# GpSimd's order in a block, and x0's rows copied per block of 32, in a one-core DLRM tower

## The chip, the cores and the metric

The kernel runs on one core of one Trainium2 chip. The metric is the device time of one launch in microseconds, the median of several executions. All traces are of single profiled executions.

## The reference

39 embedding tables are looked up for 1024 samples, which gives `e` of shape [1024, 39, 16]. A CIN (three layers) follows, then a small MLP:

```
e  = stack([tbl_f[ids[:, f]] for f in range(39)], axis=1)
Xi = e
for W, b in layers:                                  # 3 layers of 128 maps
    Xi  = einsum('hjk,bjd,bkd->bhd', W, e, Xi) + b   # j: 39 fields, k: 39 or 128 maps
    res.append(Xi.sum(axis=2))
h = concatenate([*res, dense_ctx], axis=1)           # 384 + 16
h = relu(h @ W_top1 + b_top1);  h = relu(h @ W_top2 + b_top2)
y = h @ W_top3
```

## The kernel before

The 1024 samples are cut into 8 groups of 128, and a group into 4 blocks of 32 samples (`blk` 0 to 3, `n` or `m` 0 to 31 over all groups). A block has 32 x 16 = 512 columns. Five engines run programs of their own, ordered by hand and tied by semaphores. A block is a loop over 20 steps `s`; each engine places its smaller jobs behind given steps.

**TensorE.** In each step of block n `layer1` makes two banks of products of the second layer (three matmuls each, L687, L688, L691), into five PSUM banks in turn. Behind steps 3, 5, ..., 15 stands one of seven chunks of the first layer for the next block (`layer0`, L667 to L670); behind step 2 the next block's x0 is turned (`turn_x0t`, L655); behind steps 7 and 17 stands `sum_pairs` of the block before (L701). In blk 1, `z2`, `top1` and `top2` of the group before come in as well (L710 to L731). In blk 1 and 2 the next group's gathered rows are turned by `spread_x0` (L645, four rounds of four transposes, into the shared bank `ps_misc`), here behind steps 11 and 14 of each.

**VectorE and ScalarE.** Both multiply the banks of layer 1 by x0 (`add_terms` L589, `multiply` L454). For the next block's first layer VectorE multiplies rows of x0 with shifted rows of x0 (`product`, L553), ScalarE rounds the product (`high`, L417), VectorE takes the rest (`low`, L561). Product 0 of block n + 2 stands behind step 19 of block n; behind step 2c - 1 stand low c - 1 and product c of block n + 1; low 6 stands behind step 13. `split_x1`, `sum_x1` (L566, L574) stand behind step 17. ScalarE's `store_x1` (L429) stands behind step 16, once a block: store_x1 of block m marks step 16 of block m - 1, and the intervals between these marks are the block times used below. ScalarE also stores the turned rows (`store_x0`, L407).

**SyncE (the SP queue).** x0 of a group holds three copies of the 39 rows. `copy_x0` makes copies two and three by DMA (L222) once all four rounds are stored; in the kernel before it copies a whole group (2048 columns) at once, and in the first group the first block apart. It stands where the first shifted rows of a group are due, and these (`load_shifted`, L234, three DMAs for a product, five products ahead) wait for it.

**GpSimd.** It gathers rows two groups ahead (L287, ten a block, spread over the block by `fetch`), and it sums what ScalarE multiplied. For the block's two halves p = 0 and 1: `fold` (L300, two accumulating DMAs), `add_five` twice (L308), `add_two` (L313 x2), `add_total` (L321 x2), `add_last` (L327 x2). `sum_pairs` of TensorE and some writes of ScalarE wait for `add_last`. `spread_blocks` (L342) makes the right-hand side of `sum_pairs`. `behind_product(m, c)` and `behind_low(m, c)` hold GpSimd until that product or low is done.

Of the kernel before, what the change touches and what calls it, by code (L numbers as in the profile page):

```python
# [15 lines left out]
NF = 39  # L16
# [4 lines left out]
GROUPS = B // GROUP  # L21
# [30 lines left out]
SLOTS = 5  # L52
# [2 lines left out]
LOW_AT = {2 * c + 1: c for c in range(CHUNKS0)}  # L55
HIGH_AT = {2 * c: c for c in range(CHUNKS0)}
LAYER0_AT = {2 * c + 3: c for c in range(CHUNKS0)}
Z2_AT = {i: range(13 * i, 13 * i + 13) for i in range(3)}


# [12 lines left out]
def build(nc, t):  # L73
    ctx = ExitStack()
    with ctx:
# [6 lines left out]
        def sem(name):  # L82
            return ctx.enter_context(nc.semaphore(name))
# [64 lines left out]
        s_bsum = sem("bias_sums_ready")  # L148
        s_spread = sem("rows_turned")
        s_x0 = sem("x0_turned_rows_stored")  # L150
        s_x0first = sem("first_x0_copies_loaded")
        s_x0full = sem("x0_copies_loaded")
        s_shifted = [sem(f"x0_shifted{i}_loaded") for i in range(SLOTS)]
        s_turned = sem("x0_t_turned")
        s_x0t = sem("x0_t_ready")
# [60 lines left out]

        @block.sync
        def _(sp):
            def copy_x0(g, cols, s):
                sp.wait_ge(s_x0, ROUNDS * (g + 1))  # L220
                for i in range(1, 3):
                    sp.dma_start(x0[g % 2][i * NF:(i + 1) * NF, cols], x0[g % 2][0:NF, cols]).then_inc(s, 16)  # L222

            def load_shifted(k):
                m, c = divmod(k, CHUNKS0)
                g, blk = divmod(m, BLOCKS)
                if k == 0:
                    sp.wait_ge(s_x0first, 32)
                elif blk == (g == 0) and c == 0:
                    sp.wait_ge(s_x0full, 32 * (g + 1))  # L230
                if k >= SLOTS:
                    sp.wait_ge(s_prods, k - SLOTS + 1)
                for i, s in enumerate(shifts0(c)):
                    sp.dma_start(x0_shifted[i * NF:(i + 1) * NF, k % SLOTS, :],  # L234
                                 x0[g % 2][s:s + NF, blk * COLS:(blk + 1) * COLS]).then_inc(s_shifted[k % SLOTS], 16)

            sp.dma_start(ids[:, 0, :], t["ids"][0:GROUP, :]).then_inc(s_ids0, 16)
            sp.dma_start(w0_raw, t["w0"]).then_inc(s_w0, 16)
            sp.dma_start(w0_mirror, t["w0_mirror"]).then_inc(s_w0, 16)
            sp.dma_start(ident[:], t["ident"]).then_inc(s_const, 16)  # L240
            sp.dma_start(own[:], t["own_row"]).then_inc(s_const, 16)
            sp.dma_start(bias0[:], t["b0"]).then_inc(s_const, 16)
            sp.dma_start(bias1[:], t["b1"].to_broadcast([P, H])).then_inc(s_const, 16)
            sp.dma_start(bias2[:], t["b2"]).then_inc(s_const, 16)
            sp.dma_start(w1_raw[:, 0:NF, :], t["w1"]).then_inc(s_w1, 16)
            sp.dma_start(ids[:, 1:GROUPS, :],
                         t["ids"][GROUP:B, :].rearrange("(g p) f -> p g f", p=P)).then_inc(s_ids, 16)
            sp.dma_start(w2[:], t["w2"]).then_inc(s_top_w, 16)
            sp.dma_start(wt1[:], t["wt1"]).then_inc(s_top_w, 16)
            sp.dma_start(wt2[:], t["wt2"]).then_inc(s_top_w, 16)  # L250
            sp.dma_start(wt3[:], t["wt3"]).then_inc(s_top_w, 16)
            sp.dma_start(bt1[:], t["bt1"]).then_inc(s_top_w, 16)
            sp.dma_start(bt2[:], t["bt2"]).then_inc(s_top_w, 16)
            sp.wait_ge(s_zeroed, 2)
            sp.dma_start(wt1_dense[0:D, :], t["wt1_dense"]).then_inc(s_top_w, 16)
            copy_x0(0, slice(0, COLS), s_x0first)
            for k in range(SLOTS):
                load_shifted(k)
            copy_x0(0, slice(COLS, GCOLS), s_x0full)
            for k in range(SLOTS, CHUNKS0 + SLOTS):  # L260
                load_shifted(k)
            for n in range(NB):
                g, blk = divmod(n, BLOCKS)
                for i in range(CHUNKS0):
                    k = CHUNKS0 * (n + 1) + SLOTS + i
                    if k % (CHUNKS0 * BLOCKS) == 0 and k < CHUNKS0 * NB:
                        copy_x0(k // (CHUNKS0 * BLOCKS), slice(0, GCOLS), s_x0full)
                    if k < CHUNKS0 * NB:
                        load_shifted(k)
                if blk == BLOCKS - 1:  # L270
                    if g:
                        sp.wait_ge(s_h1, g)
                    sp.dma_start(dense[0:D, :], t["dense"][:, g * GROUP:(g + 1) * GROUP]).then_inc(s_dense, 16)
                if blk == BLOCKS - 1 and g:
                    sp.wait_ge(s_yout, g)
                    sp.dma_start(t["y"][:, (g - 1) * GROUP:g * GROUP], y[:]).then_inc(s_stored, 16)
            sp.wait_ge(s_yout, GROUPS)
            sp.dma_start(t["y"][:, B - GROUP:B], y[:]).then_inc(s_stored, 16)
            sp.wait_ge(s_stored, 16 * GROUPS)

        @block.gpsimd
        def _(pool):
# [66 lines left out]
            for i in range(BLOCKS - 1):  # L349
                gather(1, FETCH[i])  # L350
            pool.wait_ge(s_own, 1)
            spread_blocks(0)
            for n in range(NB):
                if n:
                    fold(n - 1, 1)
                    spread_blocks(n)
                    behind_product(n + 1, 1)
                    add_total(n - 1, 0)
                    fetch(n, slice(0, 1))
                    behind_product(n + 1, 2)  # L360
                    add_last(n - 1, 0)
                    fetch(n, slice(1, 2))
                    behind_product(n + 1, 3)
                    add_five(n - 1, 1, 0)
                    fetch(n, slice(2, 3))
                    behind_product(n + 1, 4)
                    add_five(n - 1, 1, 1)
                    fetch(n, slice(3, 4))
                    behind_product(n + 1, 5)
                    add_two(n - 1, 1)  # L370
                    fetch(n, slice(4, 5))
                else:
                    fetch(n, slice(0, 5))
                fold(n, 0)
                if n:
                    behind_product(n + 1, 6)
                    add_total(n - 1, 1)
                    fetch(n, slice(5, 6))
                    behind_low(n + 1, 6)
                    add_last(n - 1, 1)  # L380
                    fetch(n, slice(6, 8))
                else:
                    fetch(n, slice(5, 8))
                add_five(n, 0, 0)
                fetch(n, slice(8, 9))
                add_five(n, 0, 1)
                fetch(n, slice(9, None))
                behind_product(n + 2, 0)
                add_two(n, 0)
            fold(NB - 1, 1)  # L390
            add_total(NB - 1, 0)
            add_last(NB - 1, 0)
# [7 lines left out]
        def _(act):  # L400
# [105 lines left out]
            for n in range(NB):  # L506
# [3 lines left out]
                for s in range(STEPS):  # L510
# [6 lines left out]
                        store_pair_sums(n - 1, s // 10)  # L517
                    if s == 3 and more:
                        store_x0t(n + 1)
                    if s in (12, 15) and blk in (1, 2) and g + 1 < GROUPS:  # L520
                        store_x0(g + 1, 2 * (blk - 1) + s // 15)
                    if s == 16 and more:
                        store_x1(n + 1)
                    if s == 6 and blk == 3:
# [111 lines left out]
        def _(pe):  # L636
# [9 lines left out]
                ins.then_inc(s_spread, 1)  # L646

            def turn_x0t(m):
                if m == 0:
                    pe.wait_ge(s_x0first, 32)  # L650
                else:
                    pe.wait_ge(s_x0full, 32 * (m // BLOCKS + 1))
                for i in range(TILES):
                    col = m % BLOCKS * COLS + i * P
                    ins = pe.transpose(ps_misc[:, i * ROWS0:(i + 1) * ROWS0], x0[m // BLOCKS % 2][:, col:col + P],  # L655
                                       ident[0:ROWS0, 0:ROWS0])
                ins.then_inc(s_turned, 1)
# [103 lines left out]
            for n in range(NB):  # L761
# [5 lines left out]
                for s in range(STEPS):  # L767
# [9 lines left out]
                    if s == 7 and n:  # L777
                        if more:
                            pe.wait_ge(s_x0t, n + 2)
                        if blk == 1 and g:  # L780
                            pe.wait_ge(s_z2out, g)
                        if blk == 2 and g:
                            pe.wait_ge(s_yout, g)
                        sum_pairs(n - 1, 0)
                    if s in (11, 14) and turning:
                        pe.wait_ge(s_p2out, 2 * pair_count(n - 1, 0))
                        spread_x0(g + 1, 2 * blk - 2 + s // 14)
                    if s == 17 and n:
                        if turning:
                            pe.wait_ge(s_x0, ROUNDS * (g + 1) + 2 * blk)  # L790
                        if blk == 1 and g:
                            pe.wait_ge(s_h2out, 2 * g)
                        sum_pairs(n - 1, 1)
# [74 lines left out]
```

## Time and profile before

| what | value |
|---|---|
| median of 3 runs | 1409.91 us (1409.39 to 1413.51) |
| the profiled execution | 1410.0 us, its span 1408.2 us |
| TensorE busy | 1301.3 us (92% of the span), mean granted clock 0.966 |
| VectorE, ScalarE, GpSimd busy | 1043.6, 947.4, 932.7 us |

The span leaves 1.8 us of that execution's time outside. Matmuls are pipelined, so busy time of TensorE is not peak use.

### The profile page before, as it was taken

The page shows a single profiled execution, that of the slowest core. Times are in us where ns is not written, and L with a number is a line of the kernel's source. Part 1 is how long each engine was busy: PE and PEld are TensorE (multiplying, and loading weights), DVE is VectorE, ACT ScalarE, POOL GpSimd, SP SyncE. Part 2 cuts the span into 40 slices and gives each one's busy share as a digit, 9 for nine tenths or more (in the row PEclk, how much of TensorE's full clock was granted, in tenths as well). Part 3 has the DMA queues.
Part 4 walks back from the last instruction along what each step waited for, and adds up shares of the span by engine and source line. Part 5 has one row for each costly group of instructions (what it writes and reads, how often), then busy time and mean ns, then how long its engine had stood idle before and what let it go on. Part 6 is the DMA issues. An engine that isn't in the chain of part 4 may idle for free.

```text
span 1408.2 us, 22746 instructions
## 1 busy us (share of the span) xinstructions
PE 1301.3 (92%) x6420; PEld 1050.4 (75%) x6420; DVE 1043.6 (74%) x2952; ACT 947.4 (67%) x3093; POOL 932.7 (66%) x988
## 2 busy tenths in 40 slices
PE   4179999999999998999999998999999998999996
PEld 3157777787778877788787877788777887788776
DVE  2059878868796787967888687967889678886970
ACT  1047777757676776767777586767767677776881
POOL 7775877957687676856779576866777444543462
PEclk9589999999999999999999999999999999999999
DMA  6145545552665356545556436653565345554431
GB/s 220 20 109 119 119 99 125 121 114 56 141 136 110 75 107 143 123 86 102 108 115 133 106 66 136 129 108 76 106 147 121 82 101 111 129 119 94 85 78 38
DMA packets 66105, 151.84 MB, mean 108 GB/s; under 512 B 17788, under 2 KB 23172, under 8 KB 65178
## 3 DMA queue, kind: packets, MB, share of 16 engines
q0 software_dynamic: 28416, 86.47, 32.9%
q1 hardware_dynamic: 37564, 63.93, 16.0%
q8 instruction: 51, 0.84, 0.2%
q14 instruction: 74, 0.61, 0.1%
HBM read 10.22 MB, written 0.00 MB: 7 GB/s over the span
## 4 chain that ended last, share of the span: by engine, by line
PE 73%; DVE 7%; DMA 6%; ACT 5%; POOL 3%; SPq 3%; issue 3%; DVEq 0%; POOLq 0%
PE part L687 17%; PE part L691 16%; PE part L688 16%; PE ps_top L710 5%; PE ps_x L670 4%; DMA x<-x 3%; ACT terms L454 3%; DVE terms L589 3%; PE ps_x L667 3%; PE ps_x L668 3%; POOL gathered L287 3%; DVE prods_lo L561 3%; PE ps_misc L701 3%; SPq L234 2%; DMA x_shifted<-x 2%
## 5 line engine op out<-in xcount | busy, mean ns | idle before, releaser
L454 ACT ACTIVATE terms<-part,x_t 128x128 f32<-128x128 f32 x2560 | 698.5, 400 | 257.0 <-PE part L691 247.1
L589 DVE SCALAR_TENSOR_TENSOR terms<-part,x_t,terms 128x128 f32<-128x128 f32 x2304 | 639.5, 341 | 148.2 <-PE part L691 142.3
L687 PE MATMUL part<-w_hi,x_hi 128*128 128x512 f32 (+1 forms) x1280 | 520.4, 407 | 20.9 <-DVE terms L589 20.4
L691 PE MATMUL part<-w_hi,x_lo 128*128 128x512 f32 (+1 forms) x1280 | 503.3, 393 | 0.0
L688 PE MATMUL part<-w_lo,x_hi 128*128 128x512 f32 (+1 forms) x1280 | 503.2, 393 | 0.0
L287 POOL DMA_INDIRECT gathered<-in_tbl,ids x312 | 323.5, 1037 | 65.3 <-issue 41.3
L687 PEld LDWEIGHTS part<-w_hi,x_hi 128*128 128x128 f32 x1280 | 244.8, 191 | 87.7 <-DVE terms L589 39.5
L691 PEld LDWEIGHTS part<-w_hi,x_lo 128*128 128x128 f32 x1280 | 244.3, 191 | 52.0 <-DVE x_lo L566 0.3
L308 POOL TENSOR_TENSOR terms<-terms 128x640 f32<-128x640 f32 x128 | 201.9, 1578 | 116.5 <-DVE prods L553 84.5
L688 PEld LDWEIGHTS part<-w_lo,x_hi 128*128 128x128 f32 x1280 | 245.2, 192 | 45.3
L553 DVE TENSOR_TENSOR prods<-x_shifted,x 117x512 f32<-117x512 f32 (+1 forms) x224 | 165.4, 738 | 86.7 <-DMA x_shifted<-x 86.6
L417 ACT ACTIVATE prods_hi<-prods 117x512 fp32r<-117x512 f32 (+1 forms) x224 | 150.7, 673 | 97.7 <-DVE prods L553 94.8
L561 DVE TENSOR_TENSOR prods_lo<-prods,prods_hi 117x512 fp32r<-117x512 f32 (+1 forms) x224 | 198.2, 885 | 0.2 <-ACT prods_hi L417 0.2
L313 POOL TENSOR_TENSOR terms<-terms 128x256 f32<-128x256 f32 x128 | 93.2, 750 | 109.4 <-DVE prods L553 102.8
L321 POOL TENSOR_TENSOR terms<-terms 128x256 f32<-128x256 f32 x128 | 111.2, 1023 | 72.7 <-DVE prods L553 72.7
L300 POOL DMA_DIRECT2D terms<-terms x128 | 120.2, 1107 | 11.3 <-ACT terms L454 10.5
L670 PE MATMUL ps_x<-prods_lo,w_hi 117*128 117x512 f32 (+1 forms) x224 | 94.2, 421 | 22.3 <-DVE prods_lo L561 22.3
L327 POOL TENSOR_TENSOR terms<-terms 128x128 f32<-128x128 f32 x128 | 59.5, 497 | 78.1 <-DVE prods L553 64.3
L589 DVE SCALAR_TENSOR_TENSOR terms<-part,x_t,bias 128x128 f32<-128x128 f32 x128 | 43.6, 348 | 77.0 <-PE part L691 75.1
L667 PE MATMUL ps_x<-prods_hi,w_hi 117*128 117x512 f32 (+1 forms) x224 | 90.9, 406 | 4.9 <-ACT prods_hi L417 4.9
L668 PE MATMUL ps_x<-prods_hi,w_lo 117*128 117x512 f32 (+1 forms) x224 | 90.3, 403 | 0.0
L710 PEld LDWEIGHTS ps_top<-pair_sums,w 128*128 128x128 f32 x624 | 71.9, 192 | 7.3 <-ACT pair_sums L436 6.7
(55 smaller groups left out, 924.2 us busy)
## 6 DMA issues: line engine op xcount, KB each, us to landing
terms<-terms POOLq DMA_DIRECT2D x128, 640.0 KB, 5.9
x_shifted<-x SPq DMA_DIRECT2D x640, 78.0 KB
gathered<-in_tbl,ids POOLq DMA_INDIRECT x312
x<-x SPq DMA_DIRECT2D x14, 312.0 KB
pair_sums<-in_w SPq DMA_DIRECT2D x1, 2496.0 KB, 9.6
w<-in_w SPq DMA_DIRECT2D x1, 2496.0 KB, 16.0
wt<-in_wt SPq DMA_DIRECT2D x1, 768.0 KB, 17.2
wt<-in_wt SPq DMA_DIRECT2D x1, 512.0 KB, 13.0
```

What stands on the lines that cost most here:

```text
L287: pool.indirect_dma_start(out=gathered[g % 2][:, f, :], out_offset=None, in_=t[f"tbl_{f}"], in_offset=bass.IndirectOffsetOnAxis(ap=ids[:, ...
L308: pool.tensor_tensor(x[:, 0:5, :], x[:, 0:5, :], x[:, 5:10, :], ALU.add).then_inc(s_tree, 1)
L417: act.activation(prods_hi[k % 2][0:r, :], prods[k % 2][0:r, :], ACT.Copy).then_inc(s_high, 1)
L454: ins = act.activation(terms[p][q][:, unit(i), :], part[:, k * H:(k + 1) * H], ACT.Copy, scale=x0_t[n % 2][:, 2 * p + q, j:j + 1])
L553: dve.tensor_tensor(prods[k % 2][0:r, :], x0_shifted[0:r, k % SLOTS, :], x0[g % 2][0:r, blk * COLS:(blk + 1) * COLS], ALU.mult).then_inc(s ...
L561: dve.tensor_tensor(prods_lo[k % 2][0:r, :], prods[k % 2][0:r, :], prods_hi[k % 2][0:r, :].bitcast(F32), ALU.subtract).then_inc(s_low, 1)
L589: dve.scalar_tensor_tensor(out=total, in0=parts[group_of(n, p, c, q) % PARTS][:, k * H:(k + 1) * H], scalar=x0_t[n % 2][:, 2 * p + q, j:j ...
L670: pe.matmul(ps_x1[:], w0_hi[0:r, c, :], prods_lo[k % 2][0:r, :], start=False, stop=(c == CHUNKS0 - 1)).then_inc(s_l0, 1)
L687: pe.matmul(out, hi, w1_hi[:, f, :], start=True, stop=False)
L688: pe.matmul(out, hi, w1_lo[:, f, :], start=False, stop=False)
L691: pe.matmul(out, lo, w1_hi[:, f, :], start=False, stop=True).then_inc(s_part, 1)
L710: ins = pe.matmul(ps_top[:, 0:GROUP], w2[:, j, :], pair_sums[:, j, :], start=(j == 0), stop=(j == NF - 1))
```

## The change

GpSimd's order in a block is written anew: `fold(n - 1, 1)` now stands behind product 0 of the next block, `fold(n, 0)` right behind product 5, `add_two(n - 1, 1)` behind product 6, and `add_total` and `add_last` of that half behind low 6. `spread_blocks(n)` moves from the start of the block to behind them, followed by one gather, `add_five(n, 0)` twice and `add_two(n, 0)`, and the last gathers. The gathers in between are regrouped.

SyncE copies x0 per block of 32 samples (512 columns), with two semaphores in turn: the first block of a group when its first shifted rows are due, the next ones a block apart. TensorE turns the next group's rows behind steps 11 and 14 of blk 1 as before, and behind steps 4 and 11 of blk 2 in place of 11 and 14; ScalarE stores them one step later; waits on them move along.

```diff
+SPREAD_AT = ({}, {11: 0, 14: 1}, {4: 2, 11: 3}, {})
...
-            def copy_x0(g, cols, s):
+            def copy_x0(m):
+                g, blk = divmod(m, BLOCKS)
                 sp.wait_ge(s_x0, ROUNDS * (g + 1))
+                cols = slice(blk * COLS, (blk + 1) * COLS)
                 for i in range(1, 3):
-                    sp.dma_start(x0[g % 2][i * NF:(i + 1) * NF, cols], x0[g % 2][0:NF, cols]).then_inc(s, 16)
+                    sp.dma_start(x0[g % 2][i * NF:(i + 1) * NF, cols], x0[g % 2][0:NF, cols]).then_inc(s_x0full[m % 2], 16)
...
-            copy_x0(0, slice(0, COLS), s_x0first)
-            for k in range(SLOTS):
+            copy_x0(0)
+            for k in range(CHUNKS0 + SLOTS):
+                if k == SLOTS:
+                    copy_x0(1)
                 load_shifted(k)
-            copy_x0(0, slice(COLS, GCOLS), s_x0full)
-            for k in range(SLOTS, CHUNKS0 + SLOTS):
-                load_shifted(k)
+            copy_x0(2)
             for n in range(NB):
...
                     if k % (CHUNKS0 * BLOCKS) == 0 and k < CHUNKS0 * NB:
-                        copy_x0(k // (CHUNKS0 * BLOCKS), slice(0, GCOLS), s_x0full)
+                        copy_x0(k // CHUNKS0)
                     if k < CHUNKS0 * NB:
                         load_shifted(k)
+                    if i == CHUNKS0 - 1 and n + 3 < NB and (n + 3) % BLOCKS:
+                        copy_x0(n + 3)
...
-            spread_blocks(0)
             for n in range(NB):
                 if n:
+                    behind_product(n + 1, 0)
                     fold(n - 1, 1)
-                    spread_blocks(n)
                     behind_product(n + 1, 1)
                     add_total(n - 1, 0)
                     fetch(n, slice(0, 1))
                     behind_product(n + 1, 2)
                     add_last(n - 1, 0)
-                    fetch(n, slice(1, 2))
+                    fetch(n, slice(1, 3))
                     behind_product(n + 1, 3)
                     add_five(n - 1, 1, 0)
-                    fetch(n, slice(2, 3))
+                    fetch(n, slice(3, 4))
                     behind_product(n + 1, 4)
                     add_five(n - 1, 1, 1)
-                    fetch(n, slice(3, 4))
+                    fetch(n, slice(4, 5))
                     behind_product(n + 1, 5)
+                    fold(n, 0)
+                    fetch(n, slice(5, 6))
+                    behind_product(n + 1, 6)
                     add_two(n - 1, 1)
-                    fetch(n, slice(4, 5))
+                    fetch(n, slice(6, 7))
+                    behind_low(n + 1, 6)
+                    add_total(n - 1, 1)
+                    add_last(n - 1, 1)
                 else:
                     fetch(n, slice(0, 5))
-                fold(n, 0)
-                if n:
-                    behind_product(n + 1, 6)
-                    add_total(n - 1, 1)
-                    fetch(n, slice(5, 6))
-                    behind_low(n + 1, 6)
-                    add_last(n - 1, 1)
-                    fetch(n, slice(6, 8))
-                else:
-                    fetch(n, slice(5, 8))
+                    fold(n, 0)
+                    fetch(n, slice(5, 7))
+                spread_blocks(n)
+                fetch(n, slice(7, 8))
                 add_five(n, 0, 0)
-                fetch(n, slice(8, 9))
                 add_five(n, 0, 1)
-                fetch(n, slice(9, None))
-                behind_product(n + 2, 0)
                 add_two(n, 0)
+                fetch(n, slice(8, None))
...
-                    if s in (12, 15) and blk in (1, 2) and g + 1 < GROUPS:
-                        store_x0(g + 1, 2 * (blk - 1) + s // 15)
+                    if s - 1 in SPREAD_AT[blk] and g + 1 < GROUPS:
+                        store_x0(g + 1, SPREAD_AT[blk][s - 1])
...
+                        if turning and blk == 2:
+                            pe.wait_ge(s_x0, ROUNDS * (g + 1) + 3)
...
-                    if s in (11, 14) and turning:
-                        pe.wait_ge(s_p2out, 2 * pair_count(n - 1, 0))
-                        spread_x0(g + 1, 2 * blk - 2 + s // 14)
+                    if s in SPREAD_AT[blk] and turning:
+                        if s == 4:
+                            pe.wait_ge(s_x0t, n + 2)
+                        else:
+                            pe.wait_ge(s_p2out, 2 * pair_count(n - 1, 0))
+                        spread_x0(g + 1, SPREAD_AT[blk][s])
                     if s == 17 and n:
-                        if turning:
-                            pe.wait_ge(s_x0, ROUNDS * (g + 1) + 2 * blk)
+                        if turning and blk == 1:
+                            pe.wait_ge(s_x0, ROUNDS * (g + 1) + 2)
```

## Rows read from the trace of the kernel before

**Rows 1.** Stretches between marks, group 2: length, busy (count) by engine, granted clock, DMA.
```profile
436.27:486.63 50.36, 49.92 (x298) 42.53 (x297) 31.14 (x92) 31.17 (x105) 31.54 (x34) 1.00 0.43 92
486.63:523.14 36.51, 36.35 (x176) 28.76 (x175) 32.34 (x92) 29.16 (x98) 27.15 (x30) 1.00 0.47 94
523.14:563.98 40.84, 37.26 (x164) 29.29 (x163) 33.05 (x92) 28.68 (x96) 27.94 (x32) 0.92 0.60 135
563.98:600.38 36.40, 34.79 (x164) 27.64 (x163) 33.50 (x92) 28.17 (x95) 29.59 (x32) 1.00 0.60 126
```

**Rows 2.** Same view, sum over the seven pairs of stretches around a group's start.
```profile
sum 538.27, PE 505.05 PEld 398.37 DVE 464.98 ACT 398.57 POOL 387.20; mean PE 72.15 PEld 56.91 DVE 66.43 ACT 56.94 POOL 55.31
```

**Rows 3.** Stretches of the first group and of the last starts, as rows 1.
```profile
122.92:159.39 36.47, 35.07 (x164) 27.58 (x162) 32.75 (x92) 28.23 (x94) 25.12 (x28) 1.00 0.55 117
...
1219.63:1255.22 35.59, 34.78 (x164) 27.64 (x163) 32.30 (x92) 28.19 (x95) 18.41 (x21) 1.00 0.59 128
```

**Rows 4.** Chain of work around one start of a group: start us, us, what.
```profile
519.85 0.74 SPq L222
520.63 6.78 DMA x<-x
527.43 0.75 SPq L234
534.05 3.17 DVE prods_lo L561
```

**Rows 5.** Timeline of VectorE, with the idle time before in brackets.
```profile
513.77 0.68 DVE L561 TENSOR_TENSOR prods_lo<-prods,prods_hi 117x512 fp32r<-117x512 f32 x1
517.69 0.68 DVE L561 TENSOR_TENSOR prods_lo<-prods,prods_hi 78x512 fp32r<-78x512 f32 x1
531.37 0.69 DVE L553 TENSOR_TENSOR prods<-x_shifted,x 117x512 f32<-117x512 f32 x1 [3.30 <-DMA x_shifted<-x]
572.15 1.54 DVE L561 TENSOR_TENSOR prods_lo<-prods,prods_hi 117x512 fp32r<-117x512 f32 x1
573.61 2.46 DVE L553 TENSOR_TENSOR prods<-x_shifted,x 117x512 f32<-117x512 f32 x1
```

**Rows 6.** Stretch of the half clock, columns as in rows 1.
```profile
533.93:541.27 7.34, 5.83 (x14) 4.15 (x15) 7.15 (x13) 3.43 (x13) 5.32 (x7) 0.56 0.95 195
```

**Rows 7.** Timeline of GpSimd.
```profile
513.66 1.95 POOL L300 DMA_DIRECT2D terms<-terms  x2
518.45 0.88 POOL L327 TENSOR_TENSOR terms<-terms 128x128 f32<-128x128 f32 x2
573.53 1.98 POOL L342 TENSOR_TENSOR x_blocks<-x_t,own_part 128x640 f32<-128x640 f32 x1
```

**Rows 8.** Timeline of TensorE, two places.
```profile
497.40 0.51 PE L670 MATMUL ps_x<-prods_lo,w_hi 117*128 117x512 f32 x1 [0.16 <-DVE prods_lo L561]
577.93 0.50 PE L687 MATMUL part<-w_hi,x_hi 128*128 128x512 f32 x1 [1.61 <-DVE terms L589]
```

**Rows 9.** Timeline of ScalarE before that start.
```profile
498.52 0.28 ACT L423 ACTIVATE x_t<-ps_misc 128x156 f32<-128x156 f32 x1
516.25 0.60 ACT L407 ACTIVATE x<-ps_misc 39x512 f32<-39x512 f32 x1
```

**Rows 10.** Chain at the start of the program, first block's copy.
```profile
63.48 2.50 DMA x<-x
```

**Rows 11.** The page's costliest groups: busy, mean ns | idle before, releaser.
```profile
L287 POOL DMA_INDIRECT gathered<-in_tbl,ids x312 | 323.5, 1037 | 65.3 <-issue 41.3
L308 POOL TENSOR_TENSOR terms<-terms 128x640 f32<-128x640 f32 x128 | 201.9, 1578 | 116.5 <-DVE prods L553 84.5
L313 POOL TENSOR_TENSOR terms<-terms 128x256 f32<-128x256 f32 x128 | 93.2, 750 | 109.4 <-DVE prods L553 102.8
```

**Rows 12.** Timeline of ScalarE, the multiply that needs `add_last`, and the mark.
```profile
521.12 2.17 ACT L454 ACTIVATE terms<-part,x_t 128x128 f32<-128x128 f32 x8 [1.31 <-PE part L691]
523.14 0.74 ACT L429 ACTIVATE x_hi<-ps_x,bias 128x512 fp32r<-128x512 f32 x1
```

More of the change, by code:

```diff
@@ L150, in build @@
         s_x0 = sem("x0_turned_rows_stored")
-        s_x0first = sem("first_x0_copies_loaded")
-        s_x0full = sem("x0_copies_loaded")
+        s_x0full = [sem(f"x0_copies{i}_loaded") for i in range(2)]
         s_shifted = [sem(f"x0_shifted{i}_loaded") for i in range(SLOTS)]
@@ L226, in load_shifted @@
                 g, blk = divmod(m, BLOCKS)
[L227 to L230, printed above, removed]
+                if c == 0:
+                    sp.wait_ge(s_x0full[m % 2], 32 * (m // 2 + 1))
                 if k >= SLOTS:
@@ L648, in turn_x0t @@
             def turn_x0t(m):
[L649 to L652, printed above, removed]
+                pe.wait_ge(s_x0full[m % 2], 32 * (m // 2 + 1))
                 for i in range(TILES):
```

## The prediction

> **What bounds the kernel now.** I read the page first (TensorE busy in 92% of the span), then cut the span at ScalarE's mark of each block and asked for busy time by stretch. In a group without trouble TensorE fills the stretch: 49.92 of 50.36 us in the one that holds z2 and the top layers, 36.35 of 36.51 in the next [rows 1]. The reader is to see that no order of the other engines can shorten these two by more than 0.2 to 0.4 us. The two stretches around the start of the next group are different: they have the same or less work for TensorE (164 matmuls against 176), yet take 40.84 and 36.40 us [rows 1]. All seven such pairs together take 538.27 us [rows 2], 76.9 on average. What TensorE needs for such a stretch is seen where it ran at full clock: 34.78 us [rows 3], so 69.6 for a pair. Seven pairs thus hold 538.27 - 7 x 69.56 = 51.4 us that TensorE doesn't need; this is nearly all that the change can touch.
>
> Then the chain of waits, to see what ends the loss. At one start the copy of x0's rows is issued at 519.85, takes 6.78 us in flight, only then come the shifted rows (issued from 527.43 on), and product 0 starts at 531.37 [rows 4, 5], with VectorE idle for 3.30 us [rows 5]. Then low 0 takes 3.17 us in place of 0.68 [rows 4, 5]. TensorE waits, and when it works again its granted clock is 0.56 over 7.34 us [rows 6], near its lower level (1.2 of 2.4 GHz): 14 matmuls of that stretch at half speed. In the stretch behind, a low takes 1.54 and product 0 takes 2.46 us, the latter ending 0.56 us after a spread_blocks that ran from 573.53 to 575.51 [rows 5, 7], and TensorE waits 1.61 us for VectorE's terms [rows 8].
>
> **The change, part by part.**
>
> *Copy and turn.* The store of the last of the four rounds releases the copy at 519.85 [rows 4]; it now stands at the place of the store that ran from 516.25 to 516.85 [rows 9], so the copy starts 3.0 us sooner. It moves 512 columns, not 2048. A copy of 512 columns took 2.50 us at the start of the program, on quiet queues [rows 10]; bound above by today's 6.78 [rows 4]. I take 2.5, since it is the same transfer. Shifted rows are then issued 3.0 + 4.3 = 7.3 us sooner, and product 0 could start at 531.37 - 7.3 = 524.1; VectorE wants it 3.30 us before 531.37, at 528.07. So the stall goes with 4.0 us to spare. Even with a copy of 6.78 us 3.0 of the 3.3 us go. SP's queue gets six more DMAs a group of 0.74 us each, 4.5 us in 157, and its loads run five products ahead: nothing. The copies of the later blocks are due a block later: nothing.
>
> The Trainium skill (DMA: Bandwidth & Descriptors, Anatomy of one DMA — SWDGE path) gives a DMA 2.0 us and its bytes over 436 GB/s; for 312 KB that is an estimate of 2.7 us, by which a quarter of the bytes would bring only 0.5 us. The trace disagrees: 6.78 us. The sum would be the same by both, since the sooner store alone nearly covers the stall.
>
> *The turn behind step 4.* TensorE there waits for x0_t's store, which ended at 498.80 [rows 9]. The last matmul of layer 0 behind step 3 began at 497.40 [rows 8]; with it and the six of step 4, at 34.78 us for 164 [rows 3], 0.21 each, the turn is due at 498.9: 0.1 us in hand today, about 2 us once low 0 isn't held up by spread_blocks. Nothing; bound 1 us x 6 groups. Queued behind it on TensorE is all of layer 1, and VectorE and ScalarE wait for that.
>
> *GpSimd.* spread_blocks (1.94 us) no longer stands before low 0. What stands there instead are two folds. Folds beside a low cost VectorE nothing: 513.66 to 515.61 on GpSimd, low of 0.68 us at 513.77 [rows 5, 7]. From low 6 to product 0 of the next block VectorE does no two-input work on SBUF; there the change lays, add_total 1.44, add_last 0.88, spread 1.94, a gather 1.04, two add_five 3.16, add_two 1.50, two gathers 2.08, and some 0.6 between them: 12.6 us [rows 7, 11]. Room: low 6 ended at 518.37 [rows 5] and product 0 was wanted at 528.07, 9.7 us; in the 34.8 us blocks 9 us or so. So add_two or the second add_five meets product 0, which waits 1.0 to 1.6 us, and GpSimd enters the next block some 3 us late, gaining it back in the slots behind products 1 to 4 (about 2.6 us of work in 3.3).
>
> The Trainium skill (SBUF — State Buffer, Who interferes with whom) says that a VectorE instruction with two SBUF inputs and a GpSimd instruction that reads SBUF block each other fully, in order of issue. The trace agrees (product 0 ended 0.56 us behind the spread). It speaks against this part of the change, too: the tail meets product 0.
>
> What does that cost TensorE? At 572 to 576 VectorE lost 0.86 + 1.78 = 2.6 us and TensorE waited 1.61, so VectorE has about 1.0 us in hand there. With 1.0 to 1.6 us lost, TensorE waits 0 to 0.6; I take 0.5 for each of the 14 short stretches, and nothing in the long ones, where 0.16 us is today's wait for a low held by 1.9 us.
>
> *Sum.* A short stretch: 34.78 + 0.05 + 0.5 = 35.3; fourteen: 494.6. Gain 538.27 - 494.6 = 43.7. In the first group 36.47 us stand for 35.07 of work [rows 3]; I take 1.0 from there. Together 44.7: span 1408.2 - 44.7 = 1363.5, plus the 1.8 us that lie outside the span: 1365. The median before (1409.91) is that execution's 1410.0, so nothing is to be corrected.
>
> Bounds. No wait left: 14 x 34.78 = 486.9, gain 51.4 + 1.4, 1357. All fourteen as slow as 36.40 [rows 1], that is, the copy's stall gone and VectorE held up as today: 509.6, gain 28.7, 1381.
>
> **Rivals.**
>
> *A. GpSimd's new tail costs in every block.* The long stretches too lose 0.3 us or more, and the short ones stay at 36.4. For it: the 3 us overrun above. Against: TensorE fills the long stretches, with VectorE at 32 of 36.5. Time: 1381 + 16 x 0.3 = 1386.
>
> *B. The turned rows still come late.* If the copy in traffic takes 6.8 us or more and the shifted rows then load slower (DMA is 0.95 busy in that stretch [rows 6]), half the stall stays, with the half clock: 7 x 2.5 = 17 us more than forecast, 1382.
>
> *C. Slower: add_last of the second half comes too late.* It moves behind add_total behind low 6: low 6 ended at 518.37, so it ends at about 520.8, where it ended at 519.33 [rows 7]. ScalarE's fourth multiply of the row at 521.12 needs the first half of it at about 521.9, TensorE's sum_pairs stands at 523.1 [rows 12]. In hand: 1.6 to 2.3 us. If GpSimd runs later than that in each block, because its 3 us overrun isn't made up, each further us stalls ScalarE and TensorE by 1 us in 30 blocks, and with a stall of 2 us the clock can fall again (7.34 us at 0.56, 3.2 us lost [rows 6]). To eat 44.7 us it takes 1.5 us a block, GpSimd some 3.5 us behind at step 15. Against: in the middle slots it has 0.7 us a product to catch up, 3.5 us by product 6. With 2 us a block: 1365 + 60 = 1425.
>
> *D. The change does nothing measurable.* That takes the stall not to be set by the copy; the chain says it is [rows 4]. Hardly.
>
> **How the numbers follow.** Forecast 0.66, A 0.15, B 0.09, C 0.06, D 0.02, and 0.02 for a gain beyond the bound. 1365 us is the time of the likeliest. The range 1356 to 1383 takes in the bounds, B, and the near part of A. A measurement of this kernel tells 0.3% (4.2 us) from no change. Faster 0.91 (forecast, A, B, beyond), same 0.03, slower 0.06.
>
> **What the profile after would show.** Product 0 at a group's start without idle time for x_shifted, the copy issued about 3 us sooner before the mark and landing in 2.5 to 3.5 us; the pair of stretches at 70 to 71.5 us in place of 76.9, granted clock 1.00; the other two stretches unchanged at 50.4 and 36.5; no low of 2.5 to 3.2 us at chunk 0; instead product 0 of 1.3 to 2.5 us, beside add_two or add_five. Wrong if product 0 still waits for the shifted rows, if ScalarE or TensorE wait for add_last, or if the long stretches grow.

## The result and the profile after

The changed kernel takes 1347.12 us (median of 4, 1344.44 to 1348.38) against 1411.71 us for the kernel before (median of 4 that holds the three runs shown earlier): the ratio is 0.9538, with a 95% interval of 0.9522 to 0.9554. The forecast was 1365 us with a range of 1356 to 1383: the direction is right, but the time lies 9 us below the range. The gain is 63.9 us of span (1408.2 - 1344.3) where 44.7 were forecast.

The page of the changed kernel, its first rows and three of its costliest groups:

```profile
span 1344.3 us, 22813 instructions
PE 1275.9 (95%) x6420; PEld 1040.5 (77%) x6420; DVE 1004.8 (75%) x2952; ACT 944.5 (70%) x3093; POOL 953.8 (71%) x988
...
L683 PE MATMUL part<-w_hi,x_hi 128*128 128x512 f32 (+1 forms) x1280 | 512.2, 400 | 0.1
...
L552 DVE TENSOR_TENSOR prods<-x_shifted,x 117x512 f32<-117x512 f32 (+1 forms) x224 | 159.8, 714 | 57.3 <-DMA x_shifted<-x 57.2
...
L560 DVE TENSOR_TENSOR prods_lo<-prods,prods_hi 117x512 fp32r<-117x512 f32 (+1 forms) x224 | 160.7, 717 | 0.1
```

Layer 1's first matmul has 0.1 us of idle time left in front of it in the whole program. The stretches between ScalarE's marks that answer to [rows 1] (length, busy (count) by engine in the order TensorE, its weight loads, VectorE, ScalarE, GpSimd, then granted clock, DMA share, GB/s):

```profile
415.40:465.61 50.21, 49.74 (x297) 42.32 (x295) 32.23 (x92) 31.21 (x105) 33.27 (x34) 1.00 0.44 92
465.61:501.66 36.05, 36.05 (x176) 28.85 (x175) 30.93 (x92) 29.04 (x97) 26.41 (x30) 1.00 0.47 93
501.66:536.10 34.44, 34.44 (x164) 27.82 (x163) 30.71 (x92) 28.30 (x95) 30.43 (x31) 1.00 0.69 151
536.10:570.52 34.42, 34.42 (x164) 27.75 (x163) 31.45 (x92) 28.25 (x94) 30.71 (x33) 1.00 0.66 142
```

and the sum over the seven pairs around the starts of the groups, which answers to [rows 2]:

```profile
sum 482.56, PE 482.56 PEld 388.87 DVE 436.77 ACT 396.08 POOL 407.86; mean PE 68.94 PEld 55.55 DVE 62.40 ACT 56.58 POOL 58.27
```

TensorE fills every short stretch, at full clock. The gain, place by place, from the marks of the two traces: the seven pairs 538.3 - 482.6 = 55.7 us (forecast 43.7); the last stretch of the other seven groups, 36.5 to 36.0 in the six with turned rows and 35.5 to 35.1 in the last group, together 3.1 (forecast 0); the first group's two stretches 36.47 + 36.51 to 34.69 + 35.35, 2.9 (forecast 1.0); up to the first mark 91.56 to 89.56, 2.0 (forecast 0); the rest 0.2. Sum 63.9.

In the tables below, "copy" is the stretch that ends at step 16 of blk 3 (in it a group's first shifted rows are due), "behind" the one after it, "turned" the one that ends in blk 2. Each is the mean over seven groups of the difference of two marks of store_x1 in that kernel's trace. "Idle" of TensorE is its idle time inside such a stretch, and the granted clock that of the stretch, as means over the same seven.

### The profile page after: what moved, and what is told of

Same layout as the page of the kernel before. It is cut to its first block, busy times and chain, and to the rows that moved or that the text cites. A ratio compares the mean times of both kernels' runs of the same rounds, so it can differ in the third digit from the quotient of the medians.

```text
span 1344.3 us, 22813 instructions
## 1 busy us (share of the span) xinstructions
PE 1275.9 (95%) x6420; PEld 1040.5 (77%) x6420; DVE 1004.8 (75%) x2952; ACT 944.5 (70%) x3093; POOL 953.8 (71%) x988
## 3 DMA queue, kind: packets, MB, share of 16 engines
q0 software_dynamic: 28416, 86.47, 34.9%
## 4 chain that ended last, share of the span: by engine, by line
PE 88%; ACT 4%; POOL 3%; DMA 1%; issue 1%; SPq 1%; DVE 0%; POOLq 0%
PE part L683 22%; PE part L687 21%; PE part L684 20%; PE ps_top L706 5%; PE ps_x L666 4%; PE ps_x L663 4%; PE ps_x L664 4%; PE ps_misc L697 3%; POOL gathered L289 3%; ACT terms L453 2%; PE ps_top L718 2%; ACT pair_sums L435 1%; PE ps_top L727 1%; PE ps_misc L651 1%; PE ps_misc L644 1%
## 5 line engine op out<-in xcount | busy, mean ns | idle before, releaser
L683 PE MATMUL part<-w_hi,x_hi 128*128 128x512 f32 (+1 forms) x1280 | 512.2, 400 | 0.1
L687 PE MATMUL part<-w_hi,x_lo 128*128 128x512 f32 (+1 forms) x1280 | 498.2, 389 | 0.0
L684 PE MATMUL part<-w_lo,x_hi 128*128 128x512 f32 (+1 forms) x1280 | 497.7, 389 | 0.0
L289 POOL DMA_INDIRECT gathered<-in_tbl,ids x312 | 353.7, 1134 | 71.8 <-issue 54.5
L683 PEld LDWEIGHTS part<-w_hi,x_hi 128*128 128x128 f32 x1280 | 241.0, 188 | 59.9 <-DVE terms L588 11.0
L552 DVE TENSOR_TENSOR prods<-x_shifted,x 117x512 f32<-117x512 f32 (+1 forms) x224 | 159.8, 714 | 57.3 <-DMA x_shifted<-x 57.2
L416 ACT ACTIVATE prods_hi<-prods 117x512 fp32r<-117x512 f32 (+1 forms) x224 | 154.7, 690 | 17.0 <-DVE prods L552 16.9
L560 DVE TENSOR_TENSOR prods_lo<-prods,prods_hi 117x512 fp32r<-117x512 f32 (+1 forms) x224 | 160.7, 717 | 0.1
L323 POOL TENSOR_TENSOR terms<-terms 128x256 f32<-128x256 f32 x128 | 99.3, 843 | 69.5 <-DVE prods L552 50.0
L315 POOL TENSOR_TENSOR terms<-terms 128x256 f32<-128x256 f32 x128 | 93.4, 755 | 47.4 <-DVE prods L552 47.4
```

The lines of the kernel that those rows point to most:

```text
L289: pool.indirect_dma_start(out=gathered[g % 2][:, f, :], out_offset=None, in_=t[f"tbl_{f}"], in_offset=bass.IndirectOffsetOnAxis(ap=ids[:, ...
L416: act.activation(prods_hi[k % 2][0:r, :], prods[k % 2][0:r, :], ACT.Copy).then_inc(s_high, 1)
L552: dve.tensor_tensor(prods[k % 2][0:r, :], x0_shifted[0:r, k % SLOTS, :], x0[g % 2][0:r, blk * COLS:(blk + 1) * COLS], ALU.mult).then_inc(s ...
L560: dve.tensor_tensor(prods_lo[k % 2][0:r, :], prods[k % 2][0:r, :], prods_hi[k % 2][0:r, :].bitcast(F32), ALU.subtract).then_inc(s_low, 1)
L683: pe.matmul(out, hi, w1_hi[:, f, :], start=True, stop=False)
L684: pe.matmul(out, hi, w1_lo[:, f, :], start=False, stop=False)
```

## The experiments

My theory after the result: two causes add up, a late copy and a GpSimd operation that holds up low 0 or product 0. The first four kernels take the change apart.

**The order alone** (the kernel before with GpSimd's new order; its diff is the GpSimd part of the diff above).

> Only GpSimd's new order, with the old copy of x0 and the old turn. Theory: two causes add up. (1) A GpSimd operation that holds up low 0 or product 0 costs TensorE a wait in every block, of which the idle time in the profile shows only a part; (2) the late copy costs some 4 us at each start of a group. With the order alone, cause 1 goes: the stretch behind a group's start falls from 36.4 to 34.5 us, the one with the turned rows from 36.5 to 36.1, the one with the copy stays near 38 to 39; time 1373 to 1385. Rival: the waits of the short stretches come from the late copy and its aftermath, and the order by itself gives little: 1400 or more.

1402.53 us, ratio 0.9927 (0.9910 to 0.9943). The stretches: copy 41.6, behind 34.5, turned 35.9. Cause 1 is there, as expected, in the stretches without a copy; but the stretch with the copy grew by 1 us in place of falling by 2, so the time missed its range of 1373 to 1385.

**Copy and turn alone** (GpSimd's old order).

> Only the copy per block and the sooner turn, with GpSimd's old order. Theory: product 0 waits no more for shifted rows, and the stretch at a group's start falls from 40.8 to 35.5 to 36.5 us, but the stretch behind it stays at 36 or more and the one with the turned rows at 36.5; the first block's start is 2 us sooner; time 1372 to 1382. Rival (the copy is all): 1350.

1382.52 us, ratio 0.9775 (0.9759 to 0.9792): copy 37.3, behind 36.2, turned 36.4; time and copy stretch are just above what was expected. The two gains, 11 and 31 us, make 42 of 64: the halves help each other, and "two causes add up" is refuted.

**The copy alone** (also the turn as before).

> Only the copy per block; turn and GpSimd as before. The copy starts as late as before and has a quarter of the bytes. Theory: it lands 2 to 4 us sooner, product 0 waits 0 to 1.3 us in place of 3.3; time 1380 to 1392. If the flight of the copy under traffic hardly depends on its size, product 0 still waits 3 us and the time is 1402 or more.

1383.66 us, ratio 0.9792 (0.9776 to 0.9809): copy 37.2, behind 36.1, as with the turn. The time is in its range, and product 0 waits no more. Only a third of the 3.4 us that the copy stretch gains is idle time of TensorE (3.4 to 2.2 us); the rest goes mostly with the granted clock of the stretch, 0.92 before [rows 1] and 1.00 here:

```profile
515.90:553.07 37.17, 34.99 (x164) 27.58 (x163) 32.05 (x92) 28.48 (x96) 27.37 (x31) 1.00 0.61 137
```

But product 3 waits now, 20 us behind the mark at 515.90. First SyncE's timeline, then the chain, then VectorE's and GpSimd's timelines:

```profile
512.61 1.53 SPq L223 DMA_DIRECT2D x<-x  x2
516.18 16.13 SPq L233 DMA_DIRECT2D x_shifted<-x  x15
```
```profile
524.84 10.96 DMA x_shifted<-x
```
```profile
535.82 0.69 DVE L554 TENSOR_TENSOR prods<-x_shifted,x 117x512 f32<-117x512 f32 x1 [2.68 <-DMA x_shifted<-x]
```
```profile
522.88 1.88 POOL L301 DMA_DIRECT2D terms<-terms  x2
```

A load of shifted rows issued behind the two DMAs of the fold at 522.88 is 10.96 us in flight, where the chain of the kernel before has one at 529.01 with 2.34 us. That is a new mechanism: loads that are issued after a fold wait behind it.

**The turn alone** (`SPREAD_AT` and its waits, the whole copy, the old order).

> Only the sooner turn (steps 4 and 11 of blk 2), the copy of the whole group as before, GpSimd as before. The copy starts 3.0 us sooner with its 6.8 us of flight: product 0 waits about 0.3 us. Theory: time 1378 to 1388, and no gain at the start of the program. If the whole copy's traffic delays the first shifted rows, product 0 waits 1 us or more and the time is near 1395.

1413.62 us, ratio 0.9996 (0.9983 to 1.0010): nothing, where 1378 to 1388, or 1395 with a late load, was expected. The copy is issued 5.84 us ahead of the mark (526.89), not 3.29, and still the first shifted rows are issued 4.8 us behind it (before: 4.3):

```profile
521.05 2.13 SPq L223 DMA_DIRECT2D x<-x  x2
531.72 2.33 SPq L235 DMA_DIRECT2D x_shifted<-x  x3
```

DMA over 2 us windows shows why. The kernel before, then this one (columns as above, the last two are DMA share and GB/s):

```profile
516.00:518.00 2.00, 2.00 (x11) 1.61 (x11) 2.00 (x8) 1.65 (x6) 1.83 (x3) 1.00 1.06 210
520.00:522.00 2.00, 2.00 (x10) 1.65 (x9) 1.70 (x7) 0.88 (x4) 1.67 (x3) 1.00 0.98 198
524.00:526.00 2.00, 2.00 (x10) 1.74 (x11) 2.00 (x7) 1.15 (x5) 1.99 (x2) 1.00 0.30 59
```
```profile
520.00:522.00 2.00, 2.00 (x10) 1.62 (x9) 1.94 (x8) 1.65 (x6) 1.83 (x3) 1.00 1.03 205
524.00:526.00 2.00, 2.00 (x10) 1.64 (x9) 1.45 (x6) 1.12 (x5) 1.69 (x3) 1.00 1.04 210
528.00:530.00 2.00, 2.00 (x12) 1.78 (x10) 2.00 (x6) 1.39 (x6) 1.98 (x2) 1.00 0.31 50
```

From fold(n, 0), issued at 513.66 [rows 7] and at 517.84 here, the 16 DMA engines are full at about 210 GB/s until some 1 us behind the mark in both. A copy that is issued sooner then only shares the engines longer. The small copy does so too: in the kernel of copy and turn it is issued 2.55 us sooner against the mark than in the copy alone, and the first shifted rows follow at +0.6 us in place of +0.3.

The next four kernels are the changed kernel with one part taken back or moved.

**The whole copy put back.**

```diff
+            copy_x0(0, slice(0, COLS), s_x0first)
...
+            copy_x0(0, slice(COLS, GCOLS), s_x0full)
...
+                        copy_x0(k // (CHUNKS0 * BLOCKS), slice(0, GCOLS), s_x0full)
```

> The changed kernel with the copy of a whole group at once, as before. Theory now: all transfers share the DMA engines, and two folds fill them for some 6 us; a transfer that meets them takes 7 to 11 us in place of 2 to 3. The whole copy then lands 2 to 3 us later than the small one, the first shifted rows of a group are issued later, and those for product 4 meet the fold behind product 0 and come 2 us or more late: the stretch at a group's start takes 36 to 37.5 us in place of 34.4, time 1358 to 1368. Rival (with the sooner turn the size of the copy no longer matters, as the prediction had it): within 2 us of the changed kernel.

1383.96 us, ratio 0.9802 (0.9766 to 0.9839): copy 38.9, the other stretches as in the changed kernel. The kind of loss is as expected, its size twice that, and the time is above its range of 1358 to 1368: the first shifted rows are issued at 517.06, 2.1 us behind the mark, product 0 waits 1.0 to 1.5 us, and products 2 and 3 together 4 to 5.3 us. With the same copy and the same turn the kernel of the turn alone had them at +4.8: GpSimd's order alone has brought them forward by 2.7 us, since its fold(n, 0) starts 11.4 us ahead of the mark in place of 9.1.

**The old turn put back.**

```diff
-SPREAD_AT = ({}, {11: 0, 14: 1}, {4: 2, 11: 3}, {})
+# rounds 2 and 3 behind steps 11 and 14 of blk 2, stored behind 12 and 15
```

> The changed kernel with the turn behind steps 11 and 14 of blk 2, as before; copy per block and GpSimd's order stay. The copy starts 2.5 us later. Theory: product 0 of a group is in time, but the shifted rows for product 4 meet the fold: product 4 waits 1 to 3 us, time 1352 to 1362. Rival (the turn brings nothing, as it brought nothing alone): within 2 us of the changed kernel.

1367.8 us, ratio 0.9698 (0.9680 to 0.9716): copy 37.2, the rest as changed. The turn that brought nothing alone is worth 20 us here, more than the 5 to 15 expected: product 3 (not 4, as I had counted here and in the one before) waits 3.3 to 4.6 us at six of the seven starts.

**spread_blocks put back.**

```diff
                     fold(n - 1, 1)
+                    spread_blocks(n)
                     behind_product(n + 1, 1)
...
-                spread_blocks(n)
+                if not n:
+                    spread_blocks(n)
```

> The changed kernel with spread_blocks back behind the fold, ahead of product 1. Theory: low 0 is held up in each block again (2.5 us in place of 0.7), TensorE shows an idle time of only 0.1 to 1 us but loses more than it shows: the stretch with the turned rows takes 36.5 in place of 36.0 us, the short ones 34.9 to 35.5; time 1355 to 1364. Rival (the place of spread_blocks is without weight, the folds' place made the gain): within 2 us of the changed kernel.

1359.2 us, ratio 0.9636 (0.9620 to 0.9652): copy 34.9, behind 35.7, turned 36.0. Its place is worth 12 us. One part missed: the turned stretch keeps its 36.0 us, where 36.5 was expected. Low 0 takes 1.4 us there in most groups and not 2.54 as before (in the copy stretch 1.95 and not 3.16), since spread_blocks starts sooner, and that much TensorE hardly feels (0.04 us of idle time a stretch).

**The start.** 

```diff
             for k in range(CHUNKS0 + SLOTS):
-                if k == SLOTS:
+                if k == CHUNKS0:
                     copy_x0(1)
```

> The changed kernel with the second block's copy issued behind the shifted loads of chunks 5 and 6 of the first block, not ahead of them. SP's queue spent 1.5 us on it while product 5 waited 2.8 us for its rows. Theory: the first mark comes 1 to 1.6 us sooner and all else stays: 1345.5 to 1346.5. Rival: block 1's rows come late and the second stretch takes the gain back: 1347 or more.

1344.55 us, ratio 0.9530 (0.9514 to 0.9546); beside 0.9538 (0.9522 to 0.9554) the two can't be told apart by time, and 1345.5 to 1346.5 was expected. From the first copy's issue to the first mark it takes 85.70 - 61.71 = 24.0 us, in the changed kernel 89.56 - 62.88 = 26.7, in the kernel before 91.56 - 62.54 = 29.0. The traces thus show 2.7 us for this edit, where 1 to 1.6 were expected, and 2.3 us for the smaller second copy in the change itself. The other kernels bear out the second figure: with the large second copy it takes 29.1 to 29.3 us in four more traces, with the small one 26.7 to 26.9 in five, and 27.5 and 25.4 in two.

The last four test the new mechanism and what GpSimd has in hand.

**The fold behind product 1**, in the kernel of copy and turn alone:

```diff
-                    fold(n - 1, 1)
                     spread_blocks(n)
                     behind_product(n + 1, 1)
+                    fold(n - 1, 1)
```

> Copy per block, sooner turn and GpSimd's old order, with one thing changed: fold(n - 1, 1) stands behind product 1 and not ahead of spread_blocks. Theory (shifted rows issued behind a fold come 7 to 11 us later): product 4 of a group waits no more than 1 us where it waited 2.4 to 3.3, the stretch at a group's start falls from 37.3 to 35.5 to 36.3; time 1368 to 1377. Rival (SP's rate of issue limits the loads): product 4 waits as long as before, 1381 or more.

1365.96 us, ratio 0.9672 (0.9647 to 0.9696): 17 us gained by this edit. Copy 35.4, behind 36.0, turned 35.9. The waits of 2.4 to 3.3 us at product 3 are gone; product 4 waits 1.6 to 2.0 us, more than the 1 expected. Time and stretch came out just below their ranges (1368 to 1377, 35.5 to 36.3), against SP's rate of issue as the limit. But the edit does a second thing: with the fold gone from in front of it spread_blocks starts sooner, and low 0 takes 0.77 us in the mean in place of 1.80. So not all of the 17 us is the loads'. The stretch behind stays at 36.0: in three groups product 1 takes 2.43 us there, beside a spread_blocks.

**spread_blocks moved, nothing else**, in the kernel before:

```diff
                     fold(n - 1, 1)
-                    spread_blocks(n)
                     behind_product(n + 1, 1)
...
                     add_last(n - 1, 1)
+                    spread_blocks(n)
                     fetch(n, slice(6, 8))
```

> The kernel before with only spread_blocks moved, behind the last low and add_last; folds, copy and turn as before. Theory: the part of the order that frees low 0 is this one: the stretch behind a group's start falls from 36.2 to 34.5 to 35, that with the turned rows from 36.5 to 36.1; the stretch with the copy stays at 39 to 42; time 1395 to 1403, as with the whole order. Rival (the folds' place frees low 0): 1408 or more.

1399.21 us, ratio 0.9905 (0.9884 to 0.9927): copy 41.5, behind 34.7, turned 35.9, as with the whole order (41.6, 34.5, 35.9). So the move of spread_blocks is enough to free low 0 (0.71 us in the mean, 1.94 before). What low 0 gives back is waited for elsewhere in the copy stretch: product 0 waits 3.0 to 3.4 us as before, and then product 3 waits 3.2 to 5.6 us, where it waited 0.5 to 2.1. Two rows of VectorE's timeline, products 2 and 3 of that start:

```profile
534.97 0.69 DVE L553 TENSOR_TENSOR prods<-x_shifted,x 117x512 f32<-117x512 f32 x1 [1.33 <-DMA x_shifted<-x]
541.54 0.69 DVE L553 TENSOR_TENSOR prods<-x_shifted,x 117x512 f32<-117x512 f32 x1 [3.20 <-DMA x_shifted<-x]
```

**One and two more operations** ahead of add_total and add_last of the second half:

```diff
                     behind_low(n + 1, 6)
+                    pad(n, 1)     # or 2: spread_blocks' product written once more
                     add_total(n - 1, 1)
```

> The changed kernel with one more spread_blocks (the same product written once more, 1.3 to 1.9 us) ahead of add_total and add_last of the second half, in each block. It tests what add_last has in hand, 1.6 to 2.3 us by the prediction. Theory: one such operation is nearly hidden, but product 0 and low 1 are held up more; time 1347 to 1358. Rival (GpSimd's tail is at its limit): each block loses 1 us or more, 1375 and up.

> The same with two more operations, one behind the other: 2.6 to 3.8 us. Theory: beyond the 1.6 to 2.3 us in hand; add_last comes 1 us or more late for ScalarE and TensorE in 30 blocks: 1370 to 1420. If GpSimd's queue had room for this too, 1360 or less.

1355.05 us with one (0.9599, 0.9572 to 0.9626) and 1381.9 us with two (0.9775, 0.9752 to 0.9797): 8 and 35 us lost. TensorE's waits in the changed kernel, with one, and with two (us in total, times, longest):

```profile
PE ps_misc L697 <- POOL terms L329: 4.3, 2, 3.9
```
```profile
PE ps_misc L707 <- POOL terms L329: 9.8, 10, 3.9
```
```profile
PE ps_misc L712 <- POOL terms L330: 32.4, 24, 3.9
```

Of these, 4.3, 4.4 and 5.2 us lie at the program's ends; between them the changed kernel has no such wait, one operation makes 8 (5.4 us) and two make 21 (27.2 us). One is nearly hidden, two are not, as expected. The operation itself takes 1.26 us.

What ties the runs together is when the first shifted rows of a group are issued, against the mark of blk 2, and how many of the 15 loads of products 0 to 4 are issued when the fold behind them starts (both in the third group):

| kernel | first rows issued | loads out | TensorE idle, us | granted clock | copy stretch, us |
|---|---|---|---|---|---|
| changed (product 4 waits up to 1.4 us at three starts) | -1.9 | 13 | 0.0 | 1.00 | 34.4 |
| spread_blocks put back | -1.9 | 11 | 0.2 | 1.00 | 34.9 |
| old turn put back | 0.0 | 9 | 2.1 | 0.99 | 37.2 |
| copy alone | +0.3 | 9 | 2.2 | 1.00 | 37.2 |
| copy, turn | +0.6 | 9 | 2.1 | 0.99 | 37.3 |
| copy, turn, fold later | +0.7 | 12 | 0.7 | 1.00 | 35.4 |
| whole copy put back | +2.1 | 7 | 3.2 | 0.98 | 38.9 |
| order alone | +4.1 | 7 | 4.9 | 0.95 | 41.6 |
| before | +4.3 | 8 | 3.4 | 0.92 | 40.7 |
| spread_blocks moved | +4.4 | 8 | 5.4 | 0.97 | 41.5 |
| turn alone | +4.8 | 8 | 3.7 | 0.92 | 41.1 |

The fold starts 7 to 8 us behind the mark (later where product 0 is late, and where it stands behind product 1). Fifteen loads at 0.75 us or more take 12 us; those still to be issued when the fold starts come late. With 7 loads out product 2 waits, with 8 or 9 mostly product 3, with 12 product 4, with 13 product 4 at some starts. The count isn't the whole account: with spread_blocks put back 11 are out and no product waits; low 0 is held up there, so the products are wanted later, but that this is the reason was not tested.

## Why the prediction was right and wrong

**The step that failed** is in the sum: "A short stretch: 34.78 + 0.05 + 0.5 = 35.3; fourteen: 494.6". Measured, fourteen take 482.6, 34.47 each. These 12.0 us are most of the 19.2 us that were missed. Two parts:

*34.78 us was not TensorE's need* (5 us over fourteen, with the 0.05). I took busy time from a stretch with a wait. TensorE's timeline of the kernel before, at the wait of [rows 8]:

```profile
575.71 0.39 PE L688 MATMUL part<-w_lo,x_hi 128*128 128x512 f32 x1
575.94 0.39 PE L691 MATMUL part<-w_hi,x_lo 128*128 128x512 f32 x1
577.93 0.50 PE L687 MATMUL part<-w_hi,x_hi 128*128 128x512 f32 x1 [1.61 <-DVE terms L589]
578.27 0.39 PE L688 MATMUL part<-w_lo,x_hi 128*128 128x512 f32 x1
```

Starts are 0.23 us apart when it runs. Across the wait they are 1.99 apart, and the next is 0.34 behind: 1.76 + 0.11 = 1.87 us lost, of which the profile shows 1.61 as idle. The rest, 0.26 us, counts as busy: the last matmul's modelled end and the first one's slow start. It isn't peculiar to this wait: 19 waits of TensorE among such matmuls at full clock, of 0.15 to 1.87 us in that trace, each hide 0.26 to 0.28 us. The stretch of 35.59 us [rows 3] had lost 35.59 - 34.42 = 1.17, not 0.81. Likewise the turned stretches, where I saw 0.16 us of idle time and costed nothing: they lost 0.45 us each, with the last group's stretch 3.1 in all. The same holds for the bound of 1357 us, which was no bound.

*0.5 us of wait behind product 0 was too much* (7 us). GpSimd's tail does meet product 0, as the prediction said. GpSimd's timeline of the changed kernel, then VectorE's:

```profile
532.75 1.44 POOL L323 TENSOR_TENSOR terms<-terms 128x256 f32<-128x256 f32 x2
534.15 0.87 POOL L329 TENSOR_TENSOR terms<-terms 128x128 f32<-128x128 f32 x2
534.99 1.25 POOL L344 TENSOR_TENSOR x_blocks<-x_t,own_part 128x640 f32<-128x640 f32 x1
536.39 0.98 POOL L289 DMA_INDIRECT gathered<-in_tbl,ids  x1 [0.15 <-issue]
537.39 3.11 POOL L310 TENSOR_TENSOR terms<-terms 128x640 f32<-128x640 f32 x2
540.46 1.43 POOL L315 TENSOR_TENSOR terms<-terms 128x256 f32<-128x256 f32 x2
```
```profile
540.95 1.50 DVE L552 TENSOR_TENSOR prods<-x_shifted,x 117x512 f32<-117x512 f32 x1
```

Product 0 takes 1.50 us, 0.82 too long, and ends 0.56 us behind add_two, where 1.0 to 1.6 too long were forecast; in most blocks it isn't held up at all (7 of the 32 products 0 take over 0.9 us). TensorE has no idle time in that stretch (34.42 us busy of 34.42), so VectorE's 1.0 us in hand was enough. That VectorE with two SBUF inputs and a GpSimd instruction that reads SBUF block each other (the Trainium skill, SBUF — State Buffer, Who interferes with whom) agrees with this row as it did with those of before.

**The first group and the start.** 1.0 us was taken from the first group, 2.9 measured, by the same hidden part. The start wasn't costed: the smaller second copy is worth 2.3 us there.

**Copy and turn.** Right that product 0's stall goes; the copy and its two issues took 3.9 us (495.82 to the first shifted load at 499.74), 3.3 forecast. Wrong in how: "Even with a copy of 6.78 us 3.0 of the 3.3 us go" is refuted by the turn alone, which gained nothing. And "its loads run five products ahead: nothing" holds only with the new order: in the kernel with copy and turn alone product 3 waits 2.4 to 3.3 us. That this part of the forecast came near is luck: all three edits were there together. The 3.0 us that the copy was to start sooner are 2.55 against the mark (5.84 - 3.29), and the prediction took its time in flight as fixed. With the old order of the folds, the time from the copy's issue to the first shifted load grows with the sooner issue, from 7.6 to 10.7 us for the whole copy and from 3.6 to 6.5 us for the small one; with the new order it is 7.9 and 3.9 us. Rival B named full DMA engines, but put them at the copy and not at the fold; it didn't come about.

**Rival C** had the right mechanism and a little too much in hand. One operation more (1.26 us) cost 0.3 us a block and two (2.5 us) cost 1.2, which by my estimate leaves 1.0 to 1.4 us in hand where 1.6 to 2.3 were taken. In the changed kernel add_last comes in time.

**Rival A** fell: the long stretches lost nothing and gained 0.4 us where rows are turned. **The turn behind step 4**: no wait of TensorE for x0_t in the changed kernel, as forecast. (The chances listed for "faster" add up to 0.92, not to 0.91.)

What stays open: why the order alone makes the copy stretch 1 us longer than before. The fold's new place isn't the reason: spread_blocks moved alone, with the folds where they were, shows the same (41.5 us); TensorE idles more there (4.9 and 5.4 us against 3.4) at a higher granted clock (0.95 and 0.97 against 0.92). Open too is how the edit of the start compares with the changed kernel in time, and how the 17 us of the later fold divide between the loads and low 0.

## What to carry to other kernels

A transfer's price is what it has in front of it: see when the DMA engines are full, and which large transfer fills them, before moving a small one. Three edits that are worth 11, 30 and 0 us alone were worth 64 together, because the small copy, the sooner turn and GpSimd's new order each clear the way for the next; judge them together, and by taking one back at a time. For a bound on the busiest engine take a stretch without any wait, or count from start to start, and not its busy time in a stretch that waits.

## What the runs showed of the hardware

- The two DMAs of a fold (640 KB each) and the copy hold all 16 DMA engines at a share of about 1.0 and some 210 GB/s; a 78 KB load issued behind a fold takes 9.8 to 11.5 us in the chain of the copy alone, in place of 2.3. The Trainium skill (DMA: Bandwidth & Descriptors, Issuing engines are not separate DMA queues) says that DMAs of all issuing engines run on the same 16 DMA engines and interleave; the traces agree: SyncE's load waits behind GpSimd's fold (10.96 us).
- The two issues of one small copy on SyncE take 1.53 us at 78.38 us in the changed kernel, at a DMA share of 0.34, and 4.46 us at 511.55 there, at a share of 1.03.
- A wait of TensorE at full clock costs 0.26 to 0.28 us more than the profile's idle time (19 waits of the kernel before).
- The granted clock of the copy stretch was 0.92 in the mean before, at 3.4 us of idle time, and 1.00 with the small copy alone, at 2.2 us; with spread_blocks moved it was 0.97 at 5.4 us, so the sum of the idle time doesn't tell the clock by itself.
- GpSimd's spread_blocks takes 1.94 us where VectorE's low runs beside it and 1.25 us where nothing of the kind does, so moving it shortened it by a third (means 1.91 and 1.26 us).
